# Two GNN layers on one core: eight sets of buffers for the first chunks, extremes of the chunks by TensorE, nodes ahead of edges

## The edit

Chunks 4 to 7 of the first octet get buffers of their own (`early_rows`, which first holds `dst`), so the octet is gathered without a reload of the ring. The extremes are spread on a diagonal, summed over the partitions by TensorE and read from PSUM. ScalarE normalises all five pieces of nodes first, and then the edges of the octet in pairs of chunks; TensorE works through the octet ahead of its loop. In layer 1 the projection by `m2` and the product with `m3b` become one, by the product of the two matrices, made once.

```diff
-        dst_buf = sb("dst_buf", [MIN_P, 3 * CHUNK], I32)
+        early_rows = sb("early_rows", [P, HEAD_COLS])
...
+        def gath_of(c):
+            return gath[:, c, :, :] if c < RING else early_gath[:, c - RING, :, :]
+        def lhs_of(c):
+            return lhs[:, c, :] if c < RING else early_lhs[:, c - RING, :]
...
 # SyncE
-            for r in range(RING):
-                sp.dma_start(idst[:, r, :], ids[r * P:(r + 1) * P, :]).then_inc(ids_loaded[0][r], 16)
+            sp.dma_start(early_ids, ids[0:OCTET * P, :].rearrange("(c p) k -> p c k", p=P)
+                         ).then_inc(early_ids_loaded, 16)
...
-            sp.wait_ge(extremes_ready, 4)
-            sp.dma_start(lo_table[0, 0:FULL].rearrange("(p k) -> p k", k=3), lo3[:, :]).then_inc(extremes_stored, 16)
...
-            sp.dma_start(chunk_lo[:, :], lo_table.partition_broadcast(P)).then_inc(extremes_loaded, 16)
-            sp.dma_start(hi_row[:, :], hi_table).then_inc(extremes_loaded, 16)
...
-            def load_chunk(layer, q, i, r):
+            def load_chunk(layer, q, i, r, slot_used=RING):
...
-                sp.wait_ge(summed[layer], q * N_CHUNKS + c + 1)
+                sp.wait_ge(summed[layer], q * N_CHUNKS + c + 1 + RING - slot_used)
...
+                        with sp.If(q < 1):
+                            for r in range(RING):
+                                load_chunk(layer, q, 2, r, slot_used=OCTET)
...
 # GpSimd
+            def gather_early(c):
+                for t in range(K):
+                    pool.indirect_dma_start(
+                        out=gath_of(c)[:, t, :], out_offset=None, in_=x,
+                        in_offset=bass.IndirectOffsetOnAxis(ap=early_ids[:, c, t:t + 1], axis=0),
+                    ).then_inc(gathered_apart[c], 16)
...
-                    gather_group(0, x, 0, 0)
-                    gather_group(0, x, 0, 1)
+                    pool.wait_ge(early_ids_loaded, 16)
+                    for c in range(RING):
+                        gather_early(c)
+                    pool.wait_ge(extremes_ready, 4)
+                    for c in range(RING, OCTET):
+                        gather_early(c)
...
 # ScalarE
-            normalise_edges(0)
-            normalise_piece(0)
-            copy_sums(0, 0)
-            normalise_piece(1)
-            normalise_edges(1)
...
-            for c in range(RING, OCTET):
-                normalise_edges(c)
-                copy_sums(0, c)
+            act.wait_ge(extremes_summed, 1)
+            nc.scalar.copy(chunk_lo[:, :], ps_lo).then_inc(lo_placed, 1)
+            normalise_piece(0)
+            normalise_piece(1)
+            act.wait_ge(m2_turned, 1)
+            nc.scalar.copy(m2_t[:, :], ps_m2t).then_inc(m2_turned_copied, 1)
+            act.wait_ge(m23_done, 1)
+            nc.scalar.copy(m2_s[:, :], ps_m23).then_inc(m23_copied, 1)
+            nc.scalar.copy(mb23_s[:, :], ps_mb23).then_inc(m23_copied, 1)
+            for n in range(2, PIECES):
+                normalise_piece(n)
+            for pair in range(RING):
+                normalise_edges(pair)
+                copy_sums(0, 2 * pair)
+                copy_sums(0, 2 * pair + 1)
...
 # VectorE
+            def spread(into, values):
+                nc.vector.tensor_tensor(into.rearrange("p (a k) -> p a k", k=3),
+                                        values[:, :].unsqueeze(1).broadcast_to([MIN_P, MIN_P, 3]),
+                                        ident[0:MIN_P, 0:MIN_P].unsqueeze(2).broadcast_to([MIN_P, MIN_P, 3]),
+                                        ALU.mult).then_inc(extremes_spread, 1)
...
+            piece_stats(0)
+            for n in range(1, PIECES):
+                piece_stats(n, piece_rstd(n - 1))
+            finish(piece_rstd(PIECES - 1))
...
+            edge_stats_of(0)
+            finish(edge_rstd_steps(0))
+            sweeps_and_steer()
+            for pair in range(RING):
+                if pair + 1 < RING:
+                    edge_stats_of(pair + 1)
+                first_step(2 * pair)
+                first_step(2 * pair + 1)
+                if pair + 1 < RING:
+                    finish(edge_rstd_steps(pair + 1))
...
 # TensorE
+            nc.tensor.matmul(ps_lo[:, 0:FULL], ones, lo_spread, start=True, stop=True).then_inc(extremes_summed, 1)
...
+            products(0, 0, 0, 0, early_h=True)
+            for c in range(OCTET):
+                if c:
+                    project(0, c - 1)
+                sum_messages(0, 0, c // RING, c % RING, early_h=True)
+                if c + 1 < OCTET:
+                    products(0, 0, (c + 1) // RING, (c + 1) % RING, early_h=True)
...
-                nc.tensor.matmul(ps_proj, mb2_s[:, :], deg[:, :], start=False, stop=True).then_inc(projected[1], 1)
-                pe.wait_ge(projection_copied, g + 1)
-                nc.tensor.matmul(ps_proj2, m3b_s[:, :], sums2[:, :], start=True, stop=True).then_inc(updated, 1)
+                nc.tensor.matmul(ps_proj, mb23_s[:, :], deg[:, :], start=False, stop=True).then_inc(projected[1], 1)
```

More of the change, by code:

```diff
@@ L60 @@
 assert OCTETS * 2 + 1 == GROUPS and LEFT == 2
+HEAD_LHS, HEAD_IDS = RING * CHUNK, 2 * RING * CHUNK
+HEAD_COLS = HEAD_IDS + OCTET * 2 * K
 assert TAIL_K * TAIL_ROWS == TAIL and GROUPS * RING == N_CHUNKS and MIN_P * 3 == FULL
@@ L110, in gnn_kernel @@
         hi_t = sb("hi_t", [1, 1])
+        span3 = sb("span3", [MIN_P, 3])
+        span_t = sb("span_t", [1, 1])
         span_max = sb("span_max", [1, 1])
@@ L119, in gnn_kernel @@
         sums = sb("sums", [P, WINDOW])
-        sums2 = sb("sums2", [P, WINDOW])
+        m2_t = sb("m2_t", [P, HID])
+        mb23_s = sb("mb23_s", [1, HID])
         deg = sb("deg", [1, WINDOW])
@@ L124, in gnn_kernel @@
         ones_h = sb("ones_h", [P, 1], BF16)
[L126 to L135, removed]
+        edge_stats = sb("edge_stats", [P, 2 * K, 6])
+        edge_half = sb("edge_half", [P, 2 * K])
+        edge_diff = sb("edge_diff", [P, 2 * K])
+        edge_squares = sb("edge_squares", [P, 2 * K])
+        edge_mean = sb("edge_mean", [P, 2 * K])
+        edge_var = sb("edge_var", [P, 2 * K])
+        edge_newton = sb("edge_newton", [P, 2 * K])
+        edge_seed = sb("edge_seed", [P, 2 * K], I32)
+        edge_rstd = sb("edge_rstd", [P, 2 * K])
+        edge_nmr = sb("edge_nmr", [P, 2 * K])
         stats = sb("stats", [ROWS, 2, PIECE_TILES, 6])
@@ L159, in gnn_kernel @@
         mb4_s = sb("mb4_s", [1, HID])
-        ones_row = sb("ones_row", [1, ROWS])
-        mb2_s = sb("mb2_s", [1, HID])
+        ones_row = sb("ones_row", [1, P])
+        mb2_s = sb("mb2_s", [HID, 1])
         psum = ctx.enter_context(nc.psum_tensor("psum", [P, 8, 512], F32))
-        dst3 = dst_buf[:, :].rearrange("p (k e) -> p k e", k=3)
+        dst3 = early_rows[0:MIN_P, 0:3 * CHUNK].bitcast(I32).rearrange("p (k e) -> p k e", k=3)
+        early_ids = early_rows[:, HEAD_IDS:HEAD_COLS].bitcast(I32).rearrange("p (c k) -> p c k", k=2 * K)
+        early_gath = early_rows[:, 0:HEAD_LHS].rearrange("p (r k f) -> p r k f", r=RING, f=HID)
+        early_lhs = early_rows[:, HEAD_LHS:HEAD_IDS].rearrange("p (r e) -> p r e", r=RING)
         dst_t = dst_tail[:, :]
@@ L178, in gnn_kernel @@
         ps_proj = psum[:, 4, 0:WINDOW]
-        ps_proj2 = psum[:, 5, 0:WINDOW]
+        ps_m2t, ps_m23, ps_mb23 = psum[:, 4, 0:HID], psum[:, 5, 0:HID], psum[0:1, 5, HID:2 * HID]
         ps_w2 = psum[0:ROWS, 5, :]
         ps_t = psum[:, 5, 0:BN]
-        ps_c = psum[:, 2, 0:BN]
+        ps_c = psum[:, 5, 0:BN]
         ps_a, ps_b = psum[0:ROWS, 6, :], psum[0:ROWS, 7, :]
         ps_w4 = psum[0:ROWS, 6, :]
-        ps_iota = psum[:, 7, 0:WINDOW]
+        ps_iota = (psum[:, 2, 0:WINDOW], psum[:, 7, 0:WINDOW])
+        ps_lo, ps_span = psum[:, 6, 0:N_CHUNKS], psum[0:1, 7, 0:N_CHUNKS]
+        lo_spread, span_spread = u_block[0:MIN_P, 0:FULL], u_block[0:MIN_P, BN // 2:BN // 2 + FULL]
+        ones = h_block[0:MIN_P, 0:P]
+        def gath_of(c):
+            return gath[:, c, :, :] if c < RING else early_gath[:, c - RING, :, :]
+        def lhs_of(c):
+            return lhs[:, c, :] if c < RING else early_lhs[:, c - RING, :]
         def node_rows(j0, n):
@@ L213, in gnn_kernel @@
         extremes_ready = sem("extremes_ready")
-        extremes_stored = sem("extremes_stored")
-        extremes_loaded = sem("extremes_loaded")
+        extremes_spread = sem("extremes_spread")
+        extremes_summed = sem("extremes_summed")
+        lo_placed = sem("lo_placed")
+        early_ids_loaded = sem("early_ids_loaded")
+        early_feats_loaded = sems("early_feats_loaded", OCTET)
         span_steps = sem("span_steps")
@@ L240, in gnn_kernel @@
         feats_loaded = [sems(f"feats_loaded{l}_", RING) for l in range(2)]
+        gathered_apart = sems("gathered_apart", OCTET)
         gathered = [sems(f"gathered{l}_", RING) for l in range(2)]
@@ L253, in gnn_kernel @@
         projected = sems("projected", 2)
-        projection_copied = sem("projection_copied")
-        updated = sem("updated")
```

(200 more changed lines are left out.)

41 lines of the change are left out of this document (10 added, 31 removed).

## The computation

```python
def layer0(h, rbf, ...):
    x_edge = h[src] * (rbf @ W_rbf.T)
    out = zeros_like(h).at[dst].add(x_edge)
    return silu(out @ W1.T + b1) @ W2.T + b2

def layer1(h, edge_feat, ...):
    m = silu(concat([h[src], h[dst], edge_feat]) @ W1 + b1) @ W2 + b2
    agg = segment_sum(m, dst)
    return silu(concat([h, agg]) @ W3 + b3) @ W4 + b4 + h

h = maximum(layernorm(x), 0); x = x + layer0(h, edge_attr_6)
h = maximum(layernorm(x), 0); x = x + layer1(h, edge_attr_16)
```

## Baseline

| | |
|---|---|
| time, median of 3 | 4032.76 us (4032.01 to 4039.93) |
| profiled execution | 4031.93 us, span 4030.1 us |
| busy share of the span: PE, PEld, DVE, ACT, POOL | 76%, 68%, 32%, 20%, 74% |
| DMA, mean over the span | 72 GB/s |
| chain that ended last | POOL 69%, issue 25%, PE 2%, others 1% or less each |
| first gather of layer 0 from `h_table` | 128.79 us |
| first gather of layer 1 | 2059.41 us |

### One profiled run, no edit

How to read it: one execution, slowest core, us unless ns; L and a number is a source line. 1 busy time by engine, 2 the same in 40 slices (tenths; PEclk the granted TensorE clock), 3 DMA queues, 4 the chain that set the end, 5 groups by cost and what they waited for, 6 DMA issues and landing times.

```text
span 4030.1 us, 58284 instructions
## 1 busy us (share of the span) xinstructions
PE 3047.5 (76%) x18258; PEld 2731.4 (68%) x18258; DVE 1286.5 (32%) x2702; ACT 820.4 (20%) x1594; POOL 2979.3 (74%) x3142
## 2 busy tenths in 40 slices
PE   2887878788777887788767777777777777777777
PEld 1776767677667777677656666666666666667666
DVE  5533333333333333333322222222222222222222
ACT  4310101010101010101122222222222222222222
POOL 4777777777777777777747777777777777777776
PEclk9565565655665565656678888888888888888888
DMA  6222222222222222222222222222222222222222
GB/s 152 78 67 70 68 66 65 73 68 65 66 73 68 66 66 73 68 66 65 75 65 67 71 75 71 72 72 74 71 70 73 73 70 71 73 73 72 71 72 67
DMA packets 273316, 290.32 MB, mean 72 GB/s; under 512 B 119189, under 2 KB 217627, under 8 KB 271965
## 3 DMA queue, kind: packets, MB, share of 16 engines
q0 software_dynamic: 100096, 205.00, 19.5%
q1 hardware_dynamic: 157473, 71.47, 7.0%
q10 hardware_dynamic: 15711, 13.43, 1.2%
HBM read 257.57 MB, written 32.06 MB: 72 GB/s over the span
## 4 chain that ended last, share of the span: by engine, by line
POOL 69%; issue 25%; PE 2%; ACT 1%; SPq 1%; DMA 1%; DVE 1%; POOLq 0%; ACTq 0%; DVEq 0%
POOL gath L475 69%; ACT nodes L535 1%; PE psum L1069 1%; DMA hi_table<-hi_t 0%; POOLq L494 0%; ACT gath L547 0%; SPq L331 0%; PE psum L1117 0%; PE psum L1050 0%; SPq L352 0%; DVE stats L769 0%; DMA xh_table<-x_block 0%; POOLq L473 0%; SPq L351 0%; SPq L342 0%
## 5 line engine op out<-in xcount | busy, mean ns | idle before, releaser
L475 POOL DMA_INDIRECT gath<-a_table,idst x1564 | 1476.7, 944 | 511.0 <-issue 476.2
L475 POOL DMA_INDIRECT gath<-h_table,idst x1500 | 1439.0, 959 | 459.3 <-issue 456.1
L1069 PE MATMUL psum<-onehot,gath 128*128 128x112 f32 x6256 | 1250.8, 382 | 419.4 <-DVE gath L853 417.6
L1069 PEld LDWEIGHTS psum<-onehot,gath 128*128 128x128 f32 x6256 | 1181.5, 290 | 456.9 <-DVE gath L853 453.0
L853 DVE TENSOR_TENSOR gath<-gath,psum 128x1024 f32<-128x1024 f32 x392 | 477.6, 1218 | 2574.0 <-DMA gath<-h_table,idst 1117.6
L1050 PE MATMUL psum<-w_rbf_s,lhs 6*128 6x128 f32 x3128 | 588.9, 360 | 60.6 <-issue 60.6
L1050 PEld LDWEIGHTS psum<-w_rbf_s,lhs 6*128 6x128 f32 x3128 | 540.2, 264 | 94.0 <-issue 87.9
L1033 PE MATMUL psum<-ident_h,onehot 128*112 128x128 bf16 x1564 | 162.0, 264 | 409.1 <-DVE onehot L838 408.7
L1033 PEld LDWEIGHTS psum<-ident_h,onehot 128*112 128x112 bf16 x1564 | 135.3, 166 | 436.9 <-issue 436.9
L555 ACT COPY sums<-psum 128x112 f32<-128x112 f32 x392 | 96.0, 245 | 1641.4 <-PE psum L1069 1637.8
L1053 PE MATMUL psum<-win_b,lhs 128*128 128x128 f32 x3128 | 416.4, 288 | 1.1 <-ACT lhs L661 1.1
(11 more groups left out here) (104 smaller groups left out, 1746.8 us busy)
## 6 DMA issues: line engine op xcount, KB each, us to landing
gath<-a_table,idst POOLq DMA_INDIRECT x1564
gath<-h_table,idst POOLq DMA_INDIRECT x1500, 2.5
lhs<-in_ef SPq DMA_DIRECT2D x195, 64.0 KB
win_b<-b_table SPq DMA_DIRECT2D x196, 56.0 KB
idst<-in_ids SPq DMA_DIRECT2D x390, 8.0 KB
nodes<-in_x SPq DMA_DIRECT2D x5, 1120.0 KB
x_block<-in_x SPq DMA_DIRECT2D x25, 224.0 KB
h_table<-nodes ACTq DMA_DIRECT2D x5, 1120.0 KB
```

Of the source, the lines that this page charges most:

```text
L475: pool.indirect_dma_start(out=gath[0:rows, r, t, :], out_offset=None, in_=table, in_offset=bass.IndirectOffsetOnAxis(ap=idst[0:rows, r, t: ...
L1069: last = nc.tensor.matmul(ps_sum, gath[0:rows, r, t, :], onehot[0:rows, r % 2, t, :], start=(t == 0), stop=(t == k - 1))
```

## Timing with the edit

The kernel needs nearly the same time, 0.34% less.

The changed kernel takes 4018.89 us (median of 7 runs, 4014.60 to 4021.76), the kernel before 4032.01 us beside it (median of 7). The ratio is 0.9966, 95% interval 0.9954 to 0.9977: about 13 us faster. The profiled execution of the changed kernel took 4018.86 us, its span is 4017.0 us (before: 4030.1).

What follows compares the result with a forecast made beforehand. GpSimd's gathers were taken to bound nearly the whole run; 8 us lost at chunk 12, less 5 to 6 us from fast products and about 1 us at the end, was summed as 1 to 3 us more: 4035 us, range 4018 to 4046.

Steps and rivals of the forecast that it cites:

- In the first layer it counts only where the stream of gathers starts, and whether it then stands still.: Layer 0, GpSimd: number of gathers unchanged, 1500 at 1.265 us each, so only the stream's start and any stop count.
- Clearing `acc` until 49.1 us whatever the extremes do, edges near 95 us.: ScalarE at the start: clears until 49.1 us, then 44 us of node pieces and about 2 us for folded weights.
- The lead does not last: Layer 0: chunk 8's gather starts 22 us sooner, but chunk 12 waits for chunk 8's sum: 177 against 169 us.
- 8.8 us a chunk: Early chunks of layer 0: 8.8 us from sum to sum with slow matmuls, so chunk 8 is summed near 174 us.
- a quarter of the matmul sets at the fast rate: TensorE, early chunks: a quarter of some 16 sets run in 2.05 us, not 3.78, giving back 5 to 6 us.
- About 1 us saved at the end.: End of the run: one copy and one product fewer save about 1 us.
- The strongest way to the other side: TensorE runs early chunks fast, chunk 8 summed near 154 us, about 4020 us; faster by over 0.2% had chance 0.28.
- 1 to 3 us more: Whole kernel: the forecast's net sum of the later chunk 12, the faster products and the saving at the end.

## Looking back

### Why the prediction was wrong

The main cause of the measured outcome: in layer 0 the one-hot matrix, for which VectorE compares the edges' targets with the node numbers of the window, now reads the node numbers from PSUM and not from SBUF (a line of the change that the excerpt of the diff leaves out), and GpSimd's gathers are no longer held up by it: 943 ns each for 959. With that operand alone moved in the kernel before, it took 4010.99 us for 4031.94; with that operand alone moved back in the changed kernel, it took 4038.78 us, more than before. The rest of the change loses some 8 us of that gain.

- **"In the first layer it counts only where the stream of gathers starts, and whether it then stands still."** This is the step that failed. It took the pace of the gathers, 1.265 us each with the idle time, as fixed, because nothing but GpSimd's own issue stood ahead of them. But a gather's own duration depended on VectorE: mean 959 ns before, 943 ns after, over 1500 gathers 23.9 us. The rows had it: single gathers of 1.81 and 1.74 us among those of 0.94 stood in the chain of waits before, and layer 1, whose one-hot already read PSUM, had 944 ns where layer 0 had 959. The prediction used the mean of the group and did not ask why the two layers differ.
- **Clearing `acc` until 49.1 us whatever the extremes do, edges near 95 us.** Right in kind, short by 7 us: ScalarE's engine was held by issuing the weights' DMAs until 44.8 us (36.96 us before) and cleared `acc` until 57 us, so the edges started at 102.3 us. What in the new list of loads lengthened the issue was not tried, and stays open.
- **The lead does not last: chunk 12 waits for chunk 8, behind all eight early chunks, at about 177 us, 8 us lost, of which 5 to 6 come back.** The wait is the one that was forecast, its cost was put too low: the stream starts at 113.05 us, 15.7 us sooner (forecast: 22), stops for 29.20 us, and goes on with chunk 12 at 181.88 us for 170.14, 11.7 us later than before.
- **8.8 us a chunk, a quarter of the matmul sets at the fast rate.** 8.6 us were measured; four of the eight sets of products on that path ran in about 2.05 to 2.15 us, the sums all in 3.5 to 3.7. The refund of 5 to 6 us did not show: 68.7 us from the first chunk's sum to that of chunk 8, for 70.4 at 8.8 each. Two of the four fast sets stood where a new pair of chunks began, and there the chain of waits went another way, once over 3.10 us of VectorE's statistics of the next pair and once over 3.09 us of ScalarE's normalising. And chunk 8's sum also followed 2.16 us of issue at the head of TensorE's loop.
- **About 1 us saved at the end.** 2.4 us from layer 1's first gather on, in single profiled executions. In the three with the new ending that stretch took 1968.3, 1968.7 and 1970.2 us, in the two with the old one 1970.7 and 1972.2, so about 2 us is all that can be said.
- **The strongest way to the other side, TensorE fast in the early chunks, 4020 us.** The time is near it, by another way: the sums stayed slow. That 4018.89 us lies in the forecast range, near its lower end of 4018, is luck, since no term of the sum leads there.

So the sum "1 to 3 us more" was 11.7 us for the start less 2.4 us for the end, and the term that was missing, -22.4 us for the pace from chunk 12 on, turned the sign. (The sum's own terms, 8 less 5 to 6 less 1, add up to 1 to 2, and chunk 12 was reached at 170.14 us before and not at 169; neither changes the outcome.)

### What to carry to other kernels

Where GpSimd issues indirect DMAs back to back, look at the spread of their durations and not at the mean, and lay a long gather beside what VectorE does at that moment; two layers with the same gathers and different means are a question to ask. Here it was enough to put either of the operation's two inputs, even the one of eight columns, into PSUM: a gather then took 943 or 944 ns in all three kernels in which one of them lay there. And buffers that let a stream start earlier only help if what empties them keeps up: here they moved a wait from chunk 8 to chunk 12.

### What the runs showed of the hardware

In the run with the node numbers back in SBUF, 168 gathers started while VectorE built a one-hot, an operation of 1.09 us with both inputs in SBUF. The 51 that started between 0.05 and 0.95 us into it ended 0.81 to 0.83 us after it (one of them 0.78), so they lasted up to 1.85 us for 0.94. The operation itself is hardly longer than with an input in PSUM (1092 and 1084 ns), so the cost stands only in GpSimd's rows. It depends on the phase: 109 of the 168 started in the last 0.14 us of the operation and lost next to nothing (the longest took 0.96 us), since the mix, and the one-hot behind it, follow the gathers' landing. Five gathers lasted over 1.6 us between 180 and 220 us, but only one between 220 and 420 us. So 196 operations of 1.09 us, 214.0 us in all, cost layer 0 only 21.4 us (1436.5 us busy, for 1415.1 in the changed kernel).

The Trainium skill says of the port: "SBUF — State Buffer", section "SBUF: two separate sides", tells that VectorE and GpSimd share a pair of SBUF ports as an exclusive lock, and that a VectorE operation with two SBUF inputs takes it against a GpSimd operation that reads SBUF. The run with the one-hot's other input moved to PSUM agrees: longest gather 962 ns, for 1860 with both inputs in SBUF. The other direction of such a lock does not show: with both inputs in SBUF, the 161 one-hots that started while a gather was under way took 1.09 us, as the others did. That it is this port is the Trainium skill's reading; the runs show the condition and the cost.
